# Six single banks in two stages and a reordered launch in a five-stage fused network

## The diff under test

PSUM becomes one tensor of eight banks, and each stage has a layout. Stages A and D have six single banks and one pair; B, C and E have four single banks and two pairs, as before. A bank is free when all former holders of its banks are emptied.

At the launch TensorE computes the fold first; beta and beta2 go chunk by chunk behind the evictions of the turned tile; the bias rows are split on GpSimd; the tables come right after the first tile's normalization; the second tile's row statistics stand around the eigenstate, and ScalarE normalizes it. The gate's weights are both issued after the first block, and the rows of the third and fourth tile are loaded after them.

In stage D the statistics of stage E's first tile are done in two earlier tiles, into four buffers, and two post-norm steps come later. In stage E the next tile is turned in four parts instead of two, the last v2 block comes one step earlier, the rank projection waits for each part by itself, and three stores at its start are spread.

```diff
-E_TURN, E_LAG, E_V2 = (23, 26), 4, (6, 12, 18, 28)
+E_TURN, E_LAG, E_V2 = (24, 26, 28, 30), 4, (6, 12, 18, 27)
...
+        def layout(single, pair):
+            ring[:], pairs[:] = range(single), pair
+            turns[0] = 0
...
+        layout(6, (6, 6))
+        for f in range(4):
+            bank(("fold", f), "act")
+        for c in range(4):
+            bank(("t", 0, c), "act", 4 + c)
...
+        layout(4, (4, 6))
...
+        layout(6, (6, 6))
...
+        layout(4, (4, 6))
...
     def free(self, e, key):
-        n = self.P.n[key] - 4
-        if n >= 0:
-            e.wait_ge(self.ra if self.P.by[n] == "act" else self.rv, self.P.count[n])
+        for old in self.P.prev[key]:
+            self.emptied(e, old)
...
     # SyncE
-        for q in range(4, 16):
+        for q in range(4, 8):
+            self.load_xa(q)
+        e.wait_ge(k.wG[1], 16)
+        for q in range(8, 16):
             self.load_xa(q)
...
     # TensorE, beta
+        if g == 0:
+            k.free(e, ("beta", 0))
+            k.free(e, ("beta2", 0))
+            for c in range(8):
+                if c % 2 == 0:
+                    k.emptied(e, ("t", 0, c // 2))
+                for nm, w in (("beta", k.w_in), ("beta2", k.w_in2)):
+                    ins = e.matmul(k.bank((nm, 0))[:, :], w[:, c, :], x[:, c, :], start=(c == 0), stop=(c == 7))
+                    if c == 7:
+                        ins.then_inc(k.pg, 1)
+            return
     # TensorE, run_a
+        self.fold()
         e.wait_ge(k.tab, 1)
         self.turn(0)
...
-                e.wait_ge(k.tab, 4)
+                e.wait_ge(k.rows, 7)
                 e.wait_ge(k.msp, 2)
-                e.wait_ge(k.wG[0], 16)
-                e.wait_ge(k.wG[1], 16)
...
+                    if g == 0 and b == 0 and c % 4 == 0:
+                        e.wait_ge(k.wG[c // 4], 16)
...
-                if g == 0 and b == 0:
-                    self.fold()
...
     # VectorE, run_a
         self.pre(0)
-        self.split_bias()
         self.tables()
+        self.st(1, 0)
+        self.st(1, 1)
+        self.nm(1, 0)
         self.eig(0)
-        self.pre(1)
+        self.nm(1, 1)
+        self.st(1, 2)
+        self.st(1, 3)
+        self.nm(1, 2)
+        self.nm(1, 3)
     # VectorE, run_d
                     if i == 0:
-                        self.post_d(g - 1, 2)
                         self.y_d(g - 1, 3)
                     if i == 1:
                         self.stp_d(g - 1, 3)
                     if i == 2:
+                        self.post_d(g - 1, 2)
+                    if i == 4:
                         self.post_d(g - 1, 3)
...
+                if g + 1 == GE and i >= 6:
+                    self.zn(GE, i - 4)
+            if GE - g in (2, 3):
+                self.st(GE, 6 - 2 * (GE - g))
+                self.st(GE, 7 - 2 * (GE - g))
...
     # ScalarE
+    def z_second(self, b):
+        k, e = self.k, self.e
+        e.wait_ge(k.nmp, k.pre_no(1, b))
+        e.activation(k.zb[b][:, :], k.x_of(1, b)[:, :], AF.Identity, bias=k.pnm[:, 4 + b, 0:1],
+                     scale=k.prs[:, 4 + b, 0:1]).then_inc(k.za, 1)
...
+        self.fold()
         self.ev_turn(0)
+        self.z_second(0)
...
     # GpSimd: copy, copy, subtract, copy, copy, subtract, copy, each waited for
+    def split_bias(self):
+        k, e = self.k, self.e
+        own = Own(e, k.rows)
+        e.wait_ge(k.s_gb, 48)
+        own.mark(e.tensor_copy(k.bhi[:, :], k.brow[:, :]))
+        own.wait()
+        own.mark(e.tensor_copy(k.bsp[0:1, :], k.bhi[0:1, :]))
+        own.wait()
+        own.mark(e.tensor_sub(k.brow[:, :], k.brow[:, :], k.bhi[:, :]))
...
     # TensorE, rank in stage E
-        k.emptied(e, ("t", g, 3))
...
+                if r == 0 and c % 2 == 0:
+                    k.emptied(e, ("t", g, c // 2))
...
     # ScalarE, run_e
-                if j == 3 and g == GE:
-                    for b in (1, 2, 3):
-                        self.fin_block(g - 1, b)
+                if j in (1, 5, 9) and g == GE:
+                    self.fin_block(g - 1, j // 4 + 1)
```

More of the change, by code:

```diff
@@ L59, in __init__, with take, bank @@
     def __init__(self):
-        self.n, self.by, self.count = {}, [], []
-        self.m, self.pair, self.prev, self.full = {}, [], [], []
+        self.n, self.m, self.at, self.out, self.full, self.prev = {}, {}, {}, {}, {}, {}
         had = {"act": 0, "dve": 0}
-        last = {0: None, 1: None}
-        def bank(key, by):
-            self.n[key] = len(self.by)
-            had[by] += 1
-            self.by.append(by)
-            self.count.append(had[by])
-        def duo(key, pair):
[L72 to L76, removed]
+        holder = [None] * 8
+        ring, pairs, turns = [0], [4, 6], [0]
+        def take(key, first, size):
+            self.at[key] = first
+            self.prev[key] = []
+            for i in range(first, first + size):
+                if holder[i] is not None and holder[i] not in self.prev[key]:
+                    self.prev[key].append(holder[i])
+                holder[i] = key
+        def layout(single, pair):
+            ring[:], pairs[:] = range(single), pair
+            turns[0] = 0
+        def bank(key, by, at=None):
+            self.n[key] = len(self.n)
+            had[by] += 1
+            self.out[key] = (by, had[by])
+            if at is None:
+                at = ring[turns[0] % len(ring)]
+                turns[0] += 1
+            take(key, at, 1)
+        def duo(key, pair):
+            self.m[key] = len(self.m)
+            self.full[key] = sum(key[0] == "down" for key in self.m)
+            take(key, pairs[pair], 2)
         def turn(g, part=0, of=1):
@@ L80, in turn @@
                 bank(("t", g, c), "act" if g < GB or GD <= g < GE else "dve")
-        turn(0)
+        layout(6, (6, 6))
[3 more added lines that the diff above has]
+            bank(("t", 0, c), "act", 4 + c)
+        turns[0] = 0
         bank(("beta", 0), "dve")
@@ L96, in __init__ @@
                 bank(("gate", g, b, 1), "act")
-                if g == 0 and b == 0:
-                    for f in range(4):
-                        bank(("fold", f), "act")
                 duo(("down", g, b), b % 2)
+        layout(4, (4, 6))
         for g in range(GB, GC):
@@ L133, in __init__ @@
                 if j in E_TURN and g + 1 < GEND:
-                    turn(g + 1, E_TURN.index(j), 2)
+                    turn(g + 1, E_TURN.index(j), 4)
             if g + 1 < GEND:
@@ L289, in memory @@
         assert max(end_a, S + 28672) <= 212856, (end_a, S)
-        self.p1 = [nc.alloc_psum_tensor(f"p1_{i}", [128, TT], F32) for i in range(4)]
-        self.p2 = [nc.alloc_psum_tensor(f"p2_{i}", [128, D], F32) for i in range(2)]
+        self.p = nc.alloc_psum_tensor("p", [128, 8, TT], F32)
         c = self.cols
@@ L308, in semaphores @@
         self.s_const, self.s_fold = sem("const"), sem("foldin")
+        self.s_gb, self.za, self.rows = sem("gbias_in"), sem("z_second"), sem("bias_rows")
         self.xaL, self.xaS = ring("xaL", 16), ring("xaS", 16)
@@ L336, in bank, with duo @@
     def bank(self, key):
-        return self.p1[self.P.n[key] % 4]
+        return self.p[:, self.P.at[key], :]
+    def duo(self, key):
+        at = self.P.at[key]
+        return self.p[:, at:at + 2, :].rearrange("p b f -> p (b f)")
     def free(self, e, key):
-        n = self.P.n[key] - 4
-        if n >= 0:
-            e.wait_ge(self.ra if self.P.by[n] == "act" else self.rv, self.P.count[n])
+        for old in self.P.prev[key]:
+            self.emptied(e, old)
     def full(self, e, key):
@@ L347, in emptied @@
     def emptied(self, e, key):
[L348 to L357, removed]
+        if key in self.P.m:
+            e.wait_ge(self.r2, self.P.m[key] + 1)
+        else:
+            by, count = self.P.out[key]
+            e.wait_ge(self.ra if by == "act" else self.rv, count)
     def duo_full(self, e, key):
-        e.wait_ge(self.pd, self.P.full[self.P.m[key]])
+        e.wait_ge(self.pd, self.P.full[key])
     def z_done(self, e, g, b):
-        if GD <= g < GE:
+        if g == 1:
+            e.wait_ge(self.za, b + 1)
+        elif GD <= g < GE:
             e.wait_ge(self.zL[b], 16 * (g - GD + 1))
         else:
-            e.wait_ge(self.z, 4 * (g if g < GD else g - 9) + b + 1)
+            e.wait_ge(self.z, 4 * (0 if g == 0 else g - 1 if g < GD else g - 10) + b + 1)
     def xnT(self, g):
@@ L407, in x_loaded @@
             e.wait_ge(self.xaL[q % 16], 16 * (q // 16 + 1))
-        elif g > GE:
-            e.wait_ge(self.xeL[b], 16 * (g - GE))
+        elif g >= GE:
+            e.wait_ge(self.xeL[b], 16 * (g - GE + 1))
         else:
@@ L418, in x_of @@
     def x_of(self, g, b):
-        return self.xa[(4 * g + b) % 16] if g <= GB else self.xe[b] if g > GE else self.xin[b % 2]
+        return self.xa[(4 * g + b) % 16] if g <= GB else self.xe[b] if g >= GE else self.xin[b % 2]
     def fin_no(self, g, b):
@@ L449, in load_x @@
```

(84 more changed lines are left out.)

## The computation

```python
x = x + _layernorm(_L0_attn_ref(_layernorm(x), ...))   # stage A: beta, eigenstate scan, coupling, w_out; gate
                                                       # stage B: MLP 1024 -> 4096 -> 1024, silu
x = x + _layernorm(_L0_ffn_ref(_layernorm(x), ...))    # stage C: silu(x wg) * (x wu), then wd, 3072 wide
x = x + _layernorm(_L1_attn_ref(_layernorm(x), ...))   # stage D: k, v, scan of k*v, r, wo
x = x + _layernorm(_L1_ffn_ref(_layernorm(x), ...))    # stage E: u1 -> v1, gelu -> u2 -> v2, rank 256
```

```python
h = jnp.concatenate([c_r, c_i], axis=-1) @ w_out.T     # c after einsum with the coupling
gate = jax.nn.sigmoid(x_norm @ w_gate.T + b_gate)
x1 = residual + gate * h
```

## Where the time went without the edit

| | |
|---|---|
| time, median of 3 | 3300.25 us (3298.71 to 3300.68) |
| profiled execution, its own time | 3299.98 us |
| its span, slowest core | 3298.2 us |
| TensorE busy | 3177.5 us (96%) |
| VectorE busy | 1562.9 us (47%) |
| ScalarE busy | 1109.7 us (34%) |
| GpSimd busy | 431.9 us (13%) |

### One profiled run, no edit

How to read it: one execution, slowest core, us unless ns; L and a number is a source line. 1 busy time by engine, 2 the same in 40 slices (tenths; PEclk the granted TensorE clock), 3 DMA queues, 4 the chain that set the end, 5 groups by cost and what they waited for, 6 DMA issues and landing times.

```text
span 3298.2 us, 44913 instructions; the slowest of 8 cores (3291.9 to 3298.2 us)
## 1 busy us (share of the span) xinstructions
PE 3177.5 (96%) x15600; PEld 1470.5 (45%) x15600; DVE 1562.9 (47%) x2735; ACT 1109.7 (34%) x1606; POOL 431.9 (13%) x451
## 2 busy tenths in 40 slices
PE   5999999999999999999999999999999999989997
PEld 2444444444444444444444444444444444434443
DVE  7773322322232222343343333333257788786786
ACT  3554122212311221121121121211255666636665
POOL 3554111101111121000000000000000000011111
PEclk9999999999999999999999999999999999999998
DMA  6778412211221147621112112011722222264443
GB/s 170 193 196 169 126 59 82 103 58 64 83 102 58 52 128 156 131 86 58 36 71 74 36 71 74 36 64 68 138 81 74 90 88 88 93 153 141 158 156 128
DMA packets 89793, 329.29 MB, mean 100 GB/s; under 512 B 9955, under 2 KB 10339, under 8 KB 86502
## 3 DMA queue, kind: packets, MB, share of 16 engines
q1 hardware_dynamic: 55878, 193.63, 17.7%
q0 software_dynamic: 8640, 51.91, 9.9%
q10 hardware_dynamic: 25056, 80.89, 6.1%
HBM read 278.68 MB, written 99.61 MB: 115 GB/s over the span
## 4 chain that ended last, share of the span: by engine, by line
PE 78%; DVE 11%; issue 5%; ACT 3%; DMA 1%; POOL 1%; DVEq 0%; ACTq 0%; POOLq 0%; SPq 0%
PE p L722 22%; PE p L706 15%; PE p L693 15%; PE p L734 11%; PE p L663 3%; PE p L835 2%; PE p L808 2%; DVE ssq L1226 2%; PE p L610 2%; PE p L772 1%; DVE kv L1218 1%; DVE q L937 1%; DVE rbuf L1246 1%; PE p L820 1%; DVE q L938 1%
## 5 line engine op out<-in xcount | busy, mean ns | idle before, releaser
L722 PE MATMUL p<-xnT,cw 128*128 128x512 bf16 x3456 | 749.0, 380 | 3.0 <-DVE hc L1128 3.0
L722 PEld LDWEIGHTS p<-xnT,cw 128*128 128x128 bf16 x3456 | 338.4, 98 | 412.1 <-issue 5.5
L693 PE MATMUL p<-xnT,w_sb 128*128 128x512 bf16 x2304 | 498.7, 379 | 0.0
L706 PE MATMUL p<-w_sb,h 128*128 128x512 bf16 x2304 | 498.7, 379 | 0.0
L1457 ACT ACTIVATE res<-res,qnm 128x1024 f32<-128x1024 f32 x136 | 155.7, 1145 | 727.4 <-DVE res L953 726.4
L734 PE MATMUL p<-wd_sb,hc 128*128 128x512 bf16 x1728 | 374.4, 379 | 0.0
L1128 DVE SCALAR_TENSOR_TENSOR hc<-p,sg 128x512 bf16<-128x512 f32 x216 | 149.3, 692 | 473.3 <-PE p L722 473.3
L693 PEld LDWEIGHTS p<-xnT,w_sb 128*128 128x128 bf16 x2304 | 225.4, 98 | 271.8
L706 PEld LDWEIGHTS p<-w_sb,h 128*128 128x128 bf16 x2304 | 225.1, 98 | 269.7
L1540 ACT ACTIVATE sg<-p 128x512 f32<-128x512 f32 x216 | 129.0, 597 | 597.6 <-PE p L722 591.9
L1526 ACT ACTIVATE h<-p,cols_sb 128x512 bf16<-128x512 f32 x288 | 197.8, 687 | 326.4 <-PE p L693 322.3
(11 more groups left out here) (183 smaller groups left out, 3208.2 us busy)
## 6 DMA issues: line engine op xcount, KB each, us to landing
s_t<-res ACTq DMA_DIRECT2D x104, 512.0 KB, 2.6
res<-s_t SPq DMA_DIRECT2D x100, 512.0 KB, 4.2
xin<-s_t SPq DMA_DIRECT2D x54, 512.0 KB, 4.5
res<-xs SPq DMA_DIRECT2D x40, 512.0 KB, 6.7
x1r<-x_t SPq DMA_DIRECT2D x36, 512.0 KB, 7.4
w_sb<-w POOLq DMA_DIRECT2D x32, 512.0 KB, 11.8
xin<-x_t SPq DMA_DIRECT2D x32, 512.0 KB, 6.9
out<-res ACTq DMA_DIRECT2D x32, 512.0 KB, 2.8
```

What stands on the lines that cost most here:

```text
L693: ins = e.matmul(k.bank(key)[:, :], k.w1[:, i, c, :], x[:, c, :], start=(c == 0), stop=(c == 7))
L706: ins = e.matmul(ps[:, TT * h:TT * h + TT], hh, k.w2[:, c, TT * h:TT * h + TT], start=(c == 0), stop=(c == 31))
L722: ins = e.matmul(k.bank(key)[:, :], k.cw[:, s, c, :], x[:, c, :], start=(c == 0), stop=(c == 7))
```

## On the chip

The kernel now needs 0.55% more time.

The changed kernel takes 3317.91 us (median of four, 3316.07 to 3319.88) against 3299.89 us for the kernel before (now also a median of four): the ratio is 1.0055, with a 95% interval from 1.0038 to 1.0072. It is 18 us slower.

A forecast was written before the change was run, and what follows sets the result against it. TensorE, busy 96% of the span, was taken to bound the kernel. Launch 4 us won, stage A 10 won, stage D 10 lost, stage E 8 won: together 12 us won, 3288 us, range 3270 to 3308.

The forecast's parts named there:

- the sum for stage D: Stage D: single pair makes a projection wait 5.7 us in each of seven tiles, six banks return most; 10 us lost.
- perhaps 2 us of half clock behind it: Stage D: after each 5.7 us wait for the single pair, TensorE perhaps runs 2 us at half clock, in seven tiles.
- the strongest way to the other side: Stage D: nothing returned, 54 us lost over seven tiles against 24 and 8 us won; 3322 us; chance of slower 0.23.
- Stage A: Stage A: six banks end the gate's 13.2 us wait for evictions, the single pair costs some 3 us; 10 us won.
- The launch: Launch: first down projection could start near 40 instead of 47.56, second gives about 3 us back; 4 us won.
- Stage E: Stage E: four-part turn removes most of 10.0 us, spread stores save about 3, later copies cost 1 to 2 per tile; 8 won.

## Review

### Why the prediction was wrong: one pair of banks in stage D

A gain of 12 us was forecast, 3288 us in a range from 3270 to 3308 us; the kernel became 18 us slower.

**The main cause** is the layout of stage D, with six single banks and one pair in place of four and two pairs. Giving the two pairs back to that stage alone, with all else of the change kept, took the kernel from 3317.9 to 3288.6 us; putting the one pair into stage D of the kernel before, with its order of work unchanged, took it from 3302.1 to 3331.5 us. In seven tiles TensorE's second projection finds the pair still full. VectorE empties it only after the difference and the first mix for the next tile, which themselves wait for ScalarE, so TensorE waits 5.6 us (6.9 us in the first), 40.4 us in all, and then works at half clock. That this order makes one pair too few is read from VectorE's list and from the chain of waits; no run moved the emptying ahead of that work.

**The step that failed is the sum for stage D; the mechanism there was named.** The prediction read this wait off the old trace, 5.7 us in each of seven tiles "with perhaps 2 us of half clock behind it"; the trace shows 5.6 us, and 5.8 us for a projection of 3.62 us. It also said rightly that six banks would remove most of the 16.8 us that TensorE waited for the product kv: none of these waits is left in stage D. But its own terms are 40 us, or 54 us with the clock, against some 17 us returned: a loss of 23 to 37 us. It wrote 10 us, and named nothing that would pay the rest. Stage D lost 29.0 us. That step alone turned the sign: with 29 in the place of 10, the other terms being left, its sum is a loss of 7 us. The slower outcome stood beside it as the strongest way to the other side, at 3322 us (with 24 us won elsewhere, where its own terms make 22), and the range left it out.

**The half clock is a cost of its own.** It was booked as "perhaps", and its size of 2 us a tile, 14 us in all, was right. With useless matmuls in the wait stage D became 13.1 us shorter though the pair came no sooner. Nearly half of the 30.2 us that one pair costs there is therefore not the wait but the clock behind it.

**Stage A** won more than was forecast. Six banks were to remove the gate's waits for the turned tile's evictions, 13.2 us, and the single pair to cost some 3 us: 10 us won. From the first beta matmul of the second tile to stage B the kernel became 16.0 us shorter. The waits of 13.2 us went. The pair costs more than 3 us: TensorE waits 8.6 us for the gate's product, 5.5 us of it behind the launch. What the sum did not hold is the clock: three of eight stretches of 25 us had a granted clock of 0.93 before, and all have 1.00 after. That the stage counted from the first down projection shows 11.9 us, close to 10, is luck, since that figure holds a part of what the launch lost. No run took stage A apart.

**The launch** lost about 5 us, where 4 us were forecast as won: the first down projection came at 47.5 us in place of 45.5, and the second tile's first beta matmul at 64.0 in place of 59.1. The missing term was that GpSimd's splitting of the bias is not free for VectorE. The two overlapped, and the rotation tables grew from 10.1 to 16.4 us; without the splitting they took 10.1 us and the first projection came 5.5 us earlier, at 42.0 us (near 40 us was forecast), but the second tile's beta only at 58.7 us, hardly earlier than before the change. That the second projection would wait for the single pair was right, and so was its size of about 3 us: 3.07 us.

**Stage E** gave 0.7 us, where 8 us were forecast. What went is there: the waits of the turn for gelu fell from 10.0 to 6.4 us, those for the turned tile's evictions from 5.6 to 2.2 us, and those at the start from 4.6 to 2.5 us. What came back was priced too low: the first matmul of a tile now waits 10.5 us in seven tiles for the rank copies (1.2 us, once, before), since VectorE evicts the last part of the turn ahead of its last block. Removed and added nearly cancel. This is read from the two traces alone; no run took that part apart.

### What to carry to other kernels

Before a second buffer is given away, ask not whether the consumer has time in the mean but where its release stands in that engine's own order: here VectorE was busy 43 of 60 us in stage D of the changed kernel (47% of the whole span), and the pair was still emptied 5.6 us late in each of seven tiles, behind work for the next tile that waited for a third engine. Write the count times the wait into the sum, and add what the clock loses behind each wait. When a change bundles parts, its parts are to be measured alone: all of it but one layout was a gain of about half a per cent.

### What the runs showed of the hardware

A VectorE instruction on a single element of each partition, 0.15 us by itself, took 2.08 us (23.39 to 25.47) while GpSimd ran a subtraction of 128x1024 float32:

```profile
23.33 2.13 POOL L1725 TENSOR_TENSOR brow<-brow,bhi 128x1024 f32<-128x1024 f32 x1
...
27.93 2.13 POOL L1731 TENSOR_TENSOR brow<-brow,bmid 128x1024 f32<-128x1024 f32 x1
```

Another, 1.97 us from 28.11, ends with the second subtraction (30.08 and 30.06). Three more, slowed to between 0.42 and 1.01 us, also end within 0.04 us of a copy or cast of GpSimd. Ending together speaks for standing still as long as GpSimd works, rather than for running at half speed. The Trainium skill, page "SBUF — State Buffer", section "Who interferes with whom", calls the port pair that the two engines share an exclusive lock, and says that a VectorE instruction with two inputs in SBUF contends with a GpSimd instruction that reads SBUF; the trace agrees, with 2.08 us against 0.15 us. Here work moved off VectorE's list onto GpSimd was thus not out of VectorE's way: VectorE's tables took 16.4 us beside it and 10.1 us without it.

After 5.6 us of idleness 16 matmuls of 128x512 took 5.8 us instead of 3.62 us, and they began at a granted clock of 0.50. The Trainium skill, page "TensorE: Matmul & The Clock Gate", section "What's actually happening", has the throttled level as the default, released by activity; the trace agrees: behind the idle wait the clock stood at 0.50 and rose to 1.00 under work. With the wait filled with matmuls the same projection took 3.61 us, at a granted clock of 1.00.
